# Reciprocal standard deviation by Ln and Exp on ScalarE in place of Sqrt and a VectorE reciprocal

## What was changed

A constant -0.5 is stored beside the constant EPS. At three places (once in the first norm, once in each half of the second) the reciprocal standard deviation was the VectorE reciprocal of a ScalarE Sqrt. It becomes exp(-0.5 * ln(var + EPS)), as two ScalarE instructions with a drain between them, and TensorE then waits for ScalarE where it waited for VectorE.

```diff
         vec("memset", qkn[0:1, 120:121], EPS)
+        vec("memset", qkn[0:1, 122:123], -0.5)
         vdrain()
...
             wait("scalar", s_dve, m_var)
-            m_sd = act(rowsc[0:1, 2048:3072], rowsc[0:1, 3072:4096], AF.Sqrt,
-                       bias=qkn[0:1, 120:121], inc=s_act)
-            wait("vector", s_act, m_sd)
-            m_rstd = vec("reciprocal", rowsc[0:1, 1024:2048],
-                         rowsc[0:1, 2048:3072], inc=s_dve)
-            wait("tensor", s_dve, m_rstd)
+            act(rowsc[0:1, 2048:3072], rowsc[0:1, 3072:4096], AF.Ln,
+                bias=qkn[0:1, 120:121])
+            adrain()
+            m_rstd = act(rowsc[0:1, 1024:2048], rowsc[0:1, 2048:3072],
+                         AF.Exp, scale=qkn[0:1, 122:123], inc=s_act)
+            wait("tensor", s_act, m_rstd)
...
                 wait("scalar", s_dve, m_var2)
-                m_sd2 = act(rowsc[0:1, 1024:1536], rowsc[0:1, 1536:2048],
-                            AF.Sqrt, bias=qkn[0:1, 120:121], inc=s_act)
-                wait("vector", s_act, m_sd2)
-                m_rstd2 = vec("reciprocal", rowsc[0:1, 512:1024],
-                              rowsc[0:1, 1024:1536], inc=s_dve)
+                act(rowsc[0:1, 1024:1536], rowsc[0:1, 1536:2048], AF.Ln,
+                    bias=qkn[0:1, 120:121])
+                adrain()
+                m_rstd2 = act(rowsc[0:1, 512:1024], rowsc[0:1, 1024:1536],
+                              AF.Exp, scale=qkn[0:1, 122:123], inc=s_act)
                 ln2_rstd[sc2] = m_rstd2
-                wait("tensor", s_dve, m_rstd2)
+                wait("tensor", s_act, m_rstd2)
```

## What the kernel has to compute

```python
def _layernorm(x, axis=-1, eps=1e-5):
    m = jnp.mean(x, axis=axis, keepdims=True)
    v = jnp.var(x, axis=axis, keepdims=True)
    return (x - m) / jnp.sqrt(v + eps)

q = (x @ Wq.T + bq); k = (x @ Wk.T + bk); v = (x @ Wv.T + bv)   # split in heads
q = q * jnp.cos(rot); k = k * jnp.sin(rot)
scores = einsum('bshd,bthd->bhst', q, k) / sqrt(dh) * spiral_weight
out = einsum('bhst,bthd->bshd', softmax(scores), v) @ Wo.T + bo
x = _layernorm(x + out)
h = gelu(x @ proj1.T + proj1_bias)
x = _layernorm(x + h @ proj2.T + proj2_bias)
```

## The kernel as it stood

| quantity | value |
|---|---|
| time, median of 2 runs | 2298.77 us (2298.17 to 2299.36) |
| profiled execution, its own time | 2294.18 us |
| span of its slowest core (core 2) | 2292.6 us |
| spans of its eight cores | 2281.0 to 2292.6 us |
| TensorE matmul busy | 1997.7 us (87%) |
| ScalarE busy | 581.2 us (25%) |
| VectorE busy | 439.9 us (19%) |
| the chain that ended last, share of VectorE writing `rowsc` | 1% |
| ScalarE table loads | 8, of 1283 ns each |

### One profiled run, no edit

The page is one execution under the profiler, slowest core; times in us unless marked ns, Lnnn a source line. Parts: engine busy times, 40 slices in busy tenths (PEclk is TensorE's granted clock), DMA queues, the critical chain, the costliest instruction groups (busy, mean ns, idle before and its releaser), DMA issues.

```text
span 2292.6 us, 22141 instructions; the slowest of 8 cores (2281.0 to 2292.6 us)
## 1 busy us (share of the span) xinstructions
PE 1997.7 (87%) x8770; PEld 846.6 (37%) x8948; DVE 439.9 (19%) x393; ACT 581.2 (25%) x592; POOL 218.3 (10%) x368
## 2 busy tenths in 40 slices
PE   0999999899955998998897599999998999999980
PEld 0343444344421333333342244444443444444430
DVE  0111111100001334334223633200002200000014
ACT  0232323211113777777211021110000212100000
POOL 2000000000000000000000411111111111111103
PEclk9999999999978999999999699999998999999995
DMA  9643333344248000000251599999997999999952
GB/s 157 101 67 63 74 63 67 74 81 74 46 84 163 19 20 28 19 23 24 64 129 37 104 190 192 186 170 166 164 164 121 182 180 166 149 167 164 164 93 73
DMA packets 136682, 244.86 MB, mean 107 GB/s; under 512 B 75139, under 2 KB 75140, under 8 KB 136580
## 3 DMA queue, kind: packets, MB, share of 16 engines
q0 software_dynamic: 48384, 176.18, 48.6%
q1 hardware_dynamic: 88196, 67.24, 10.4%
HBM read 377.60 MB, written 33.55 MB: 179 GB/s over the span
## 4 chain that ended last, share of the span: by engine, by line
PE 82%; DMA 6%; DVE 3%; ACT 2%; SPq 2%; issue 2%; another core or an unknown queue 1%; DVEq 1%; ACTq 0%; POOLq 0%
PE psA L203 50%; PE psB L203 24%; PE psC L203 8%; DMA wslab<-p1t 3%; SPq L194 2%; ACT pt L214 2%; DMA v_scr<-stage 1%; DVE tmp_f L225 1%; DVE rowsc L225 1%; DMA ones1f_sb<-ones1f 1%; DVEq L232 1%; DMA outT<-stage 1%; DVE stage L225 1%; DVE poolq L225 0%
## 5 line engine op out<-in xcount | busy, mean ns | idle before, releaser
L203 PE MATMUL psA<-pool,wslab 128*128 128x512 bf16 x2508 | 562.4, 382 | 37.3 <-DMA wslab<-wqt 33.2
L203 PE MATMUL psA<-poolq,wslab 128*128 128x512 bf16 x2006 | 448.8, 382 | 31.8 <-DMA wslab<-p1t 15.0
L203 PE MATMUL psB<-pool,wslab 128*128 128x512 bf16 x2006 | 444.7, 379 | 4.3 <-ACT pool L214 1.9
L203 PEld LDWEIGHTS psA<-pool,wslab 128*128 128x128 bf16 x2560 | 248.1, 98 | 349.6 <-issue 62.1
L203 PEld LDWEIGHTS psA<-poolq,wslab 128*128 128x128 bf16 x2048 | 200.4, 98 | 282.3 <-issue 48.4
L214 ACT ACTIVATE pt<-psA,negB 128x1024 bf16<-128x1024 f32 x248 | 274.5, 1114 | 80.3 <-PE psA L203 80.1
L203 PEld LDWEIGHTS psB<-pool,wslab 128*128 128x128 bf16 x2048 | 197.7, 98 | 249.9 <-issue 15.0
L203 PE MATMUL psC<-pt,ones_sq_sb 128*128 128x512 bf16 (+1 forms) x614 | 184.2, 380 | 76.7 <-DMA pool<-v_scr 36.8
L214 ACT ACTIVATE pool<-psA,b_sb 128x512 bf16<-128x512 f32 x128 | 88.0, 687 | 352.3 <-PE psA L203 352.2
L203 PE MATMUL psA<-poolq,stage 128*128 128x512 bf16 x502 | 149.7, 383 | 1.5 <-ACT stage L214 0.9
L203 PE MATMUL psB<-pt,pool 128*128 128x512 bf16 x485 | 146.2, 381 | 0.6
(11 more groups left out here) (73 smaller groups left out, 658.5 us busy)
## 6 DMA issues: line engine op xcount, KB each, us to landing
wslab<-p1t POOLq DMA_DIRECT2D x128, 512.0 KB, 12.0
wslab<-p2t POOLq DMA_DIRECT2D x128, 512.0 KB, 6.3
pool<-xt POOLq DMA_DIRECT2D x16, 512.0 KB, 28.4
wslab<-wqt POOLq DMA_DIRECT2D x16, 512.0 KB, 6.5
wslab<-wkt POOLq DMA_DIRECT2D x16, 512.0 KB, 7.5
k_scr<-stage SPq DMA_DIRECT2D x16, 512.0 KB, 8.0
wslab<-wvt POOLq DMA_DIRECT2D x16, 512.0 KB, 6.1
stage<-k_scr SPq DMA_DIRECT2D x16, 512.0 KB, 3.2
```

The costliest lines, as they stand in the source:

```text
L203: ins = t.matmul(o, l, r, start=st, stop=sp)
```

## On the chip

Run time stayed within half a per cent, down by 0.46%.

The kernel became slightly faster: the ratio of the time after to the time before is 0.9954, 95% interval 0.9933 to 0.9975. Of the 2298.77 us from which the prediction set out, that is 10.6 us less (5.7 to 15.4 us), or 2288.2 us. The median went from 2296.41 us (26 runs, taken beside those of the kernel after) to 2284.68 us (27 runs); the medians take in executions in which one die ran at a lower clock, the ratio leaves them out, and the mean spans over many executions given further on take only those in which every core's granted clock was 0.952 or more.

The account below looks back on a forecast made before the run. The prediction took TensorE to wait idle for three serial one-partition rows on the path. 10.6 us from the exchanged steps plus 1 us for table load and clock gave 2298.8 - 11.6, so 2287 us, range 2281 to 2293 us.

Parts of the forecast that it names:

- The rows lie on the path: All three norm rows: TensorE takes up the next stage, or the last rows go out, only behind them.
- Three reciprocals out, three Exps in: At the three norm rows: 13.2 us of reciprocals out, 2.6 us of ScalarE steps in, so 10.6 us saved.
- The tables: First norm: Ln and Exp sharing the softmax's table saves 1.28 us more; separate tables make the whole saving 6.8 us.
- The clock behind the pause: Behind the second norm's pause: a shorter pause may spare at most 2.3 us; no more than half a microsecond taken.
- The danger that the prediction named on the slower side: After the moved pause: TensorE at 0.35 instead of 0.22 us for some 100 matmuls, 13 us, about 2301 us.
- Nothing takes the saving back: Behind the norms: the next stage's weight loads, released by the same chain, should move up with it.
- the 1 us that the prediction added for load and clock together: Likely part of the saved table load and the faster clock return, added to the 10.6 us saving.

## Afterwards

### Why the prediction was right

**The main cause.** The kernel became about 10.6 us faster (ratio 0.9954, interval 0.9933 to 0.9975) because three pieces of serial work on one partition became shorter, while TensorE stood idle behind each. VectorE's reciprocals of 6.54, 3.34 and 3.34 us were replaced by one more ScalarE step each, and one table load of 1.28 us went. TensorE's waits fell from 14.34, 8.57 and 8.58 us to 7.63, 5.92 and 6.20 us on the slowest core: 11.7 us. With the first norm changed alone the kernel took 6.2 us less (ratio 0.9973, interval 0.9958 to 0.9987), where its wait had lost 6.7 us. With the second norm changed alone the slowest core's time was inconclusive (ratio 0.9993, interval 0.9962 to 1.0024), but the spans of the eight cores, in the mean over the executions, were 5.9 us shorter (3.4 to 8.4), where its waits had lost 5.3 us; by the same measure the first norm alone gave 6.7 us (4.3 to 9.1).

**The rows lie on the path.** The prediction said that TensorE takes up the next stage, or the last outputs go out, only behind each row. This was shown by making the rows longer in the kernel before. With the first norm's reciprocal done four times, TensorE's wait grew by 19.8 us, the time by 25.5 us (19.5 to 31.3) and the mean span of the eight cores by 21.8 us (20.5 to 23.1). With the second norm's done four times in both halves, the waits grew by 20.5 us together, the time by 17.0 us (9.6 to 24.1) and the mean span by 20.4 us (18.7 to 22.0).

**Three reciprocals out, three Exps in.** The prediction put 13.2 us of reciprocals against 2.6 us of ScalarE steps, so 10.6 us saved, on the assumption that Exp costs what Sqrt cost. It does: all ScalarE steps on the row took 0.72 us for 512 elements and 1.15 us for 1024, before and after. Issued as a pair, Ln and Exp took 2.36 and 1.51 us. The second norm lost 2.65 and 2.38 us of wait, where the sum had 3.34 - 0.72 = 2.62 us each. In the last row ScalarE began its load 0.28 us later than before (3.99 us of idle instead of 3.71); with the second norm changed alone it did not, and the wait was 5.92 us. Why, no run shows. The measured 10.6 us are those of the whole change, the load included; that they are the same figure as this part of the sum is chance.

**The tables.** The prediction left open whether Ln and Exp need a load each (then 6.8 us in all) or share one, and took the saving of one load as a part of 1 us. The trace settled it: seven loads instead of eight, none between Ln and Exp, and none before the first norm's Ln, whose table was already there from the softmax (on the slowest core the last load before it came at 686 us, ahead of the softmax's steps). The Trainium skill, in "ScalarE: Activation LUTs", section "Table sets: the hidden batching unit", lists a set that holds both exp and ln, so that ln and then exp needs one load; the trace agrees (no load in between). The load is worth its own length: with the Sqrt's load moved ahead of the wait in the kernel before, TensorE's wait fell from 14.34 to 13.05 us, and the mean span of the eight cores by 3.4 us (1.2 to 5.7) for the three loads. Under "What ACT_TABLE_LOAD costs" the same page of the Trainium skill adds a drain of about 1.38 us to each load of 1.283 us; the load is 1283 ns here too, but no second part came off the wait with it.

**The clock behind the pause.** The prediction allowed up to 2.3 us for a faster return of TensorE and took half a microsecond at most. The first 18 matmuls behind the second norm's first half took 5.55 us instead of 6.23 us, so 0.7 us on that core. Its granted clock was 0.50 (the lower level, 1.2 GHz) from within the pause until 8.2 us after the first spreading matmul in the kernel before, and until 6.9 us after it with the change. Over all cores it left nothing to see: from that norm to proj2 of the second half the profiled execution took 228.5 us after and 227.8 us before. The danger that the prediction named on the slower side, TensorE running slowly for some 100 matmuls more, did not come: the granted clock of that core was 1.00 (2.4 GHz) from 1771 to 1800 us.

**Nothing takes the saving back.** So the prediction said. It looked wrong in the profiled execution: between the first norm and proj2 the cores took 269.6 us in the mean, where it had been 264.7 us, so 4.9 us of the 11.7 were missing there and the mean span fell by only 5.9 us (2285.3 to 2279.4). It held as far as the runs can tell. With only the second norm changed, and the first as before, that stretch took 269.4 us; with the first norm's row made 20 us longer, 269.8 us; with the second norm's rows longer, 264.7 us. A price of the earlier start would not appear with a later start as well. The timed executions fit this: the mean span with the whole change ranged from 2272.8 to 2279.4 us over 19 executions, and the profiled one was the longest; and with the first norm alone the mean span fell by all of the 6.7 us of its wait. What sets the stretch's length was not settled. Each kernel was profiled once, and on the slowest core the waits for weight slabs in it, though more (13 instead of 9), came to 16.0 us instead of 15.0 us.

The predicted 2287 us was the sum of these terms, a gain of 11.6 us; the waits lost 11.7 us, and the measured gain of 10.6 us (5.7 to 15.4), or 2288.2 us, cannot be told from either. That sum and waits agree to 0.1 us is partly luck: the 1 us that the prediction added for load and clock together stands against a load of 1.28 us, a last row that lost 0.28 us, and a clock that gave nothing that could be seen over all cores.

### What to carry to other kernels

Look for short work on one partition with TensorE idle behind it: here its cost was its whole duration, and the reciprocal of the long row was the largest piece of it. Where a Sqrt and a reciprocal can become Ln and Exp, count the steps and the table loads from the trace, and check which table already stands there. When the expected gain is 0.5%, do not judge it by the span of one profiled execution: compare the waits that the edit touches, which agree to a tenth of a microsecond, and take the time from many runs. The mean of all cores' spans over these runs is steadier than the slowest core's time: for the second norm alone it showed the gain that the ratio did not.

### What the runs showed of the hardware

- The reciprocal's cost goes by the elements per partition. On one partition 1024 elements took 6541 ns and 512 took 3341 ns, and on 128 partitions 1024 elements took 6553 ns (the softmax's, in the kernel after, row below). On one partition ScalarE took 1147 ns for 1024 elements of Sqrt, Ln or Exp, under a fifth of it.

```profile
L225 DVE RECIPROCAL tmp_f<-stage 128x1024 f32<-128x1024 f32 x16 | 104.8, 6553 | 2.6 <-issue 2.6
```

- A table load placed while ScalarE waits cost TensorE nothing here: loaded ahead, it took its full 1.28 us off TensorE's wait in each of the three rows (14.3 to 13.1, 8.6 to 7.3 and 8.6 to 7.3 us, mean over the cores).
- The same stretch of the same work, from the first norm's spreading matmul to proj2, took from 264.7 to 269.8 us in seven profiled executions (one each of seven kernels), while the stretches of proj2 (232.4 us) and the rows of the norms repeated to a tenth of a microsecond.
